# Graph layer with residual and layer norm: ten pieces of applied counts for eleven, base columns fetched in pairs, edge one-hots of 22 columns

**Profiler page.** One profiled execution on the slowest core, in us unless ns is written; L12 is line 12 of the kernel. 1 busy time (PEld: TensorE's weight loads), 2 busy tenths in 40 slices (PEclk: granted clock), 3 DMA queues, 4 the chain that ended last, 5 costly groups with the idle time before them and its releaser, 6 DMA issues.

```text
span 741.9 us, 22864 instructions
## 1 busy us (share of the span) xinstructions
PE 661.5 (89%) x9314; PEld 595.7 (80%) x9314; DVE 609.7 (82%) x1159; ACT 459.0 (62%) x954; POOL 264.9 (36%) x196
## 2 busy tenths in 40 slices
PE   3699977979888899999999999899999999998995
PEld 2477866868878779889889887788889889898895
DVE  7685796859999778899899898588898989888872
ACT  3147797737656556666666765566657657676672
POOL 2212000210443655636546547374365375100000
PEclk9999999979999999999999999999999999999998
DMA  6871624534474645765865464756647647654400
GB/s 194 286 233 43 198 70 145 174 116 163 148 228 154 232 153 197 219 211 180 247 197 174 148 203 156 224 178 214 205 142 267 204 155 248 213 195 155 140 15 18
DMA packets 81511, 130.58 MB, mean 176 GB/s; under 512 B 12100, under 2 KB 25126, under 8 KB 81303
## 3 DMA queue, kind: packets, MB, share of 16 engines
q1 hardware_dynamic: 73230, 115.79, 47.7%
q0 software_dynamic: 7200, 12.39, 6.0%
q10 hardware_dynamic: 974, 0.90, 0.5%
HBM read 125.80 MB, written 3.23 MB: 174 GB/s over the span
## 4 chain that ended last, share of the span: by engine, by line
PE 55%; DVE 8%; issue 3%; ACT 2%; DVEq 0%; ACTq 0%
PE x_ps L801 28%; PE count_ps L789 12%; PE win_ps L678 12%; DVE key_hot L944 2%; PE win_ps L685 2%; DVE row_hot L944 2%; PE misc_ps L813 1%; DVE onehot L910 1%; ACT counts L1530 1%; ACT counts L1535 1%; DVE y L995 0%; DVE sums_e L934 0%; ACT counts L1538 0%; DVEq L921 0%; DVE stats L1016 0%
## 5 line engine op out<-in xcount | busy, mean ns | idle before, releaser
L801 PE MATMUL x_ps<-x_parts,counts 128*125 128x256 f32 x2254 | 392.2, 301 | 10.3 <-ACT counts L1535 9.1
L1538 ACT CAST counts<-count_ps 128x490 fp32r<-128x490 f32 x552 | 321.2, 604 | 116.2 <-PE count_ps L789 110.8
L801 PEld LDWEIGHTS x_ps<-x_parts,counts 128*125 128x125 f32 x2254 | 300.3, 189 | 13.9 <-ACT counts L1535 12.4
L613 POOL DMA_INDIRECT x_gathered<-in_x_dram,x_index x144 | 213.6, 1483 | 235.9 <-PE count_ps L789 188.5
L789 PE MATMUL count_ps<-key_hot,row_hot 125*128 125x98 bf16 x2875 | 217.6, 209 | 20.8 <-ACT counts L1538 12.9
L944 DVE TENSOR_TENSOR row_hot<-iota_bf,row 125x3200 bf16<-125x3200 bf16 x115 | 209.1, 1819 | 25.3 <-PE count_ps L789 16.7
L789 PEld LDWEIGHTS count_ps<-key_hot,row_hot 125*128 125x128 bf16 x2875 | 149.7, 98 | 52.7 <-ACT counts L1538 14.8
L944 DVE TENSOR_TENSOR key_hot<-iota_bf,key 125x2500 bf16<-125x2500 bf16 x115 | 167.1, 1453 | 0.0
L678 PE MATMUL win_ps<-edges,onehot 128*32 128x128 f32 x3232 | 117.0, 283 | 10.3 <-issue 8.0
L678 PEld LDWEIGHTS win_ps<-edges,onehot 128*32 128x32 f32 x3232 | 91.8, 113 | 28.1 <-issue 21.3
L934 DVE TENSOR_TENSOR sums_e<-sums_e,win_ps 128x128 f32 x110 | 31.7, 288 | 66.2 <-PE win_ps L685 31.7
(11 more groups left out here) (218 smaller groups left out, 417.1 us busy)
## 6 DMA issues: line engine op xcount, KB each, us to landing
edges<-in_edge_attr_dram SPq DMA_DIRECT2D x101, 1024.0 KB
resid<-in_x_dram SPq DMA_DIRECT2D x25, 125.0 KB
out_dram<-y SPq DMA_DIRECT2D x25, 125.0 KB
x_gathered<-in_x_dram,x_index POOLq DMA_INDIRECT x144
region<-in_dst_dram ACTq DMA_DIRECT2D x1, 768.0 KB
win_src<-in_src_dram,clipped_int POOLq DMA_INDIRECT x23
x_index<-in_src_dram SPq DMA_DIRECT2D x9, 8.0 KB, 6.2
region<-in_L_gnn_W_node_dram SPq DMA_DIRECT2D x1, 64.0 KB
```

Of the source, the lines that this page charges most:

```text
L613: pool.indirect_dma_start(out=x_gathered[:, i, :], out_offset=None, in_=x[:, :], in_offset=bass.IndirectOffsetOnAxis(ap=x_index[:, k, i:i ...
L801: mm = pe.matmul(x_ps[m % 2][0:PB, h * 2 * D:(h + 1) * 2 * D], counts[h][:, b, :], x_parts[:, b, :, :].rearrange("p k d -> p (k d)"), star ...
L1538: ins = act.copy(counts[h][:, :, at - h * PB:at - h * PB + FILL * 2], nodes)
```

**Starting point.**

| what | us |
|---|---|
| time, median of 3 runs (lowest, highest) | 746.74 (743.5, 747.79) |
| profiled execution, its time | 743.68 |
| profiled execution, span | 741.9 |
| TensorE matmul busy | 661.5 (89%) |
| VectorE busy | 609.7 (82%) |
| ScalarE busy | 459.0 (62%) |
| GpSimd busy | 264.9 (36%) |

**Computes.**

```python
def reference(x, src, dst, edge_attr_128, W_node, b_node, W_edge, b_edge, W_msg, b_msg):
    h = x @ W_node.T + b_node
    e = edge_attr_128 @ W_edge.T + b_edge
    msg = (h[src] + e) @ W_msg.T + b_msg
    s = segment_sum(msg, dst, num_segments=n)
    deg = segment_sum(ones(E), dst, num_segments=n)
    y = x + s / maximum(deg, 1.0)[:, None]
    return (y - mean(y)) / sqrt(var(y) + 1e-5)        # over the 128 features
```

**Change tried.** A half's counts are applied in 10 pieces for 11: after fills 1 to 10, and 15 to 24. VectorE loads both registers of a slot's items before the first addition, and makes a `place` tile between the additions. The one-hots are computed in columns 0 to 21; columns 22 to 31 of the three buffers are zeroed once by GpSimd, and TensorE still reads all 32. The check that every relative destination lies inside the one-hot now asks for 22; where it fails, the kernel runs its slow general path, before and after the change.

```diff
+SPAN = 22
-PIECES = 11
+PIECES = 10
...
+            for k in range(ONEHOT_SLOTS):
+                pool.memset(onehot[:, k, :, SPAN:W], 0.0).then_inc(hot_zeroed, 1)
...
                 pe.wait_ge(onehot_ready, t + 1)
+                if t < ONEHOT_SLOTS:
+                    pe.wait_ge(hot_zeroed, t + 1)
...
-                dve.tensor_tensor(onehot[:, t % ONEHOT_SLOTS, :, :], iota_bf[:, 0:W].rearrange("p (a w) -> p a w", a=1).to_broadcast([P, TILES, W]),
-                                  rel_col[:, :, sup_of[t]:sup_of[t] + 1].to_broadcast([P, TILES, W]), ALU.is_equal).then_inc(onehot_ready, 1)
+                dve.tensor_tensor(onehot[:, t % ONEHOT_SLOTS, :, 0:SPAN], iota_bf[:, 0:SPAN].rearrange("p (a w) -> p a w", a=1).to_broadcast([P, TILES, SPAN]),
+                                  rel_col[:, :, sup_of[t]:sup_of[t] + 1].to_broadcast([P, TILES, SPAN]), ALU.is_equal).then_inc(onehot_ready, 1)
...
-            def add_sums(v):
+            def load_base(v):
                 t, k = item_of[v]
                 if k is None:
-                    at = dve.value_load(base_int[0:1, sup_of[t]:sup_of[t] + 1], min_val=0, max_val=SE_COLS - P)
-                else:
-                    at = dve.value_load(base_x[0:1, k:k + 1], min_val=X_COLS, max_val=X_COLS + X_LONG - P)
+                    return dve.value_load(base_int[0:1, sup_of[t]:sup_of[t] + 1], min_val=0, max_val=SE_COLS - P)
+                return dve.value_load(base_x[0:1, k:k + 1], min_val=X_COLS, max_val=X_COLS + X_LONG - P)
+
+            def add_sums(v, at):
+                t, k = item_of[v]
...
-                for v in items_at[u]:
-                    add_sums(v)
+                places = list(range(placed[0], min(NS, ts[-1] + 1 + (1 if u < LEAD - 1 else 2)))) if ts else []
+                placed[0] += len(places)
+                bases = [load_base(v) for v in items_at[u]]
+                for v, at in zip(items_at[u], bases):
+                    add_sums(v, at)
+                    if places:
+                        make_place(places.pop(0))
                 if n is not None:
                     add_bias(n)
-                while ts and placed[0] < min(NS, ts[-1] + 1 + (1 if u < LEAD - 1 else 2)):
-                    make_place(placed[0])
-                    placed[0] += 1
+                for p in places:
+                    make_place(p)
```

More of the change, by code:

```diff
@@ L371, in gnn_layer @@
         bias_split = sem("bias_split")
+        hot_zeroed = sem("hot_zeroed")
         early_done = sem("early_done")
@@ L1132, in check_order @@
                 link(dve.tensor_scalar(junk, part, 0.0, None, ALU.is_ge))
-                link(dve.scalar_tensor_tensor(junk, part, float(W), junk, ALU.is_lt, ALU.mult, accum_out=inside[:, i:i + 1]))
+                link(dve.scalar_tensor_tensor(junk, part, float(SPAN), junk, ALU.is_lt, ALU.mult, accum_out=inside[:, i:i + 1]))
                 if i == 3:
```

**Predicted.** TensorE was taken to bound the kernel in the steady rounds, its order of fills and pieces setting the pace. From 746.7 us, less 5 for changeovers and 2 for key one-hot waits, plus 1 for ScalarE: 741 us, range 734 to 747.

**After the run.** About level: a run takes 0.37% more time than it did.

| kernel | median us (lowest to highest) | ratio to the kernel before, 95% interval |
|---|---|---|
| before, 42 runs | 743.96 (738.99 to 749.15) | 1 |
| after, 42 runs beside them | 748.93 (738.89 to 754.9) | 1.0037 [1.0019, 1.0055] |
| after, 9 runs beside 16 of before (744.91) on one chip | 747.51 (744.67 to 751.9) | 1.0073 [1.0042, 1.0104] |

The kernel became slower by 0.4 to 0.7%, and 748.9 us lies above the range of 734 to 747. The ratio in the second row leaves out as disturbed 13 of the 42 runs after, those more than 1.5% above the fastest of them, and none of the 42 before, so it rather understates the loss: the medians of all the runs have the ratio 1.0067.

A forecast was written before the change was run, and what follows sets the result against it.

The forecast's parts named there:

- The step that failed: On VectorE, paired register loads and a placement in a wait save a few us more, nearly all becoming idle time.
- The strongest way to the other side: ScalarE can't follow four fills in a row; 0.65 us turns whole into waiting, 23 times, 15 us: 755 us.
- wait at the split: TensorE's wait at the split cast, 8.8 us in all, should stay about the same.
- The sum: Whole kernel: 746.7 - 5 - 2 + 1 = 741 us.
- Ten pieces: TensorE: each half of a round loses one pair of changeovers, 2 x 23 x 0.11 = 5 us.
- one pair of changeovers: TensorE going from fill to blocks and back: 0.11 us left of a 0.77 us slot after fill 0.22 and blocks 0.44.
- 1 us for ScalarE: ScalarE then has four fills close together, which may cost 1 us in all.
- Narrower one-hots: VectorE: 684 ns to some 500 each, 18 us over 101, nearly all becoming idle; 2 us expected back on TensorE.
- TensorE's waits for VectorE's key one-hots: TensorE waited for the key one-hots only 6.5 us, of which 2 us were expected back.
- The starting point: The time before the change from which the sum began, 746.7 us.

**Why the prediction was wrong.**

**The main cause of the measured outcome is the pair of register loads that VectorE now makes in front of the first of two additions, on which the beginning of TensorE's next work already hung.** With the loads put back apart, and nothing else changed, the kernel took 738.4 us (4 runs), a ratio of 0.9858 [0.9796, 0.9921] to the kernel before, where the changed kernel stands at 1.0037 and, in a second comparison, 1.0073: 1.8 to 2.1% of the time before, or 13 to 16 us, between runs on different chips. Compared on one chip, with 11 pieces kept in nine of the rounds, the loads are worth 5.7 us (742.3 with the pair, 736.6 without). In the traces TensorE's wait for the addition went from 1.2 us before to 16.0 after the change, and to 9.4 with the loads apart. It stands in nine rounds, those in which a slot also sums gathered x rows and needs both window banks of the two blocks before it.

**The step that failed** was the sentence that paired loads and a placement in a wait would take a few more microseconds off VectorE, nearly all of it idle time: their price was put at nothing. I counted time of VectorE, as a sum, and did not ask which of its instructions TensorE waits for. A load takes 0.65 us in front of an addition, and two take 1.27; together they save little, and all of it comes after the first addition. Where VectorE comes late and TensorE needs that very addition, as in the nine rounds with gathered rows, the pair is 0.62 us of delay. The prediction never looked at those nine slots, nor at VectorE's additions as a releaser, because the list of waits before had only 1.2 us of them. The timeline before would have shown it: at seven of the nine slots the edge matmuls began 0.54 to 0.55 us after the first addition, just as they did at all nine after the change. The addition already set their beginning; at the slot that was followed in detail TensorE was ready only 0.14 us sooner, too little for the list.

**The strongest way to the other side was the wrong one.** I had named ScalarE, unable to follow four fills in a row. Its wait at the split went from 8.8 to 3.1 us. TensorE did come earlier, but what wasn't ready was VectorE's addition in the slot behind. The shift of 1.05 us there did damage of the kind that I had looked for, at another engine. The sum had this wait at the split as unchanged, plus 1 us: that was wrong too, in the kernel's favour.

**Ten pieces: right in the sum, by luck in part.** I had 5 us from one pair of changeovers less in each half of a round, 0.11 us a pair, less 1 us for ScalarE; ten pieces alone gave 4 us (743.8 beside 747.7 us, ratio 0.9947 [0.9916, 0.9978]). But two things that the sum didn't have stand in it: the waits for the addition rose by 7.1 us, to 8.3, and the wait at the split fell by 5.7, to 3.1. The gain from the changeovers was not measured by itself. With 11 pieces kept only in the nine rounds with gathered rows, the changed kernel fell to 742.3 us (0.9932 [0.9899, 0.9966]) and its wait to 5.5 us; with the loads apart as well, to 736.6 us (0.9837 [0.9777, 0.9897]) and 1.2 us.

**Narrower one-hots: sized right on VectorE, too small for the kernel.** They fell from 684 to 519 ns, 17 us in all; of that I gave the kernel 2 us. Alone they gave 7 to 8 us (739.9 beside 748.3, ratio 0.9902 [0.9869, 0.9934]). I had bounded this by TensorE's waits for VectorE's key one-hots, 6.5 us in all, and that is no bound. With them alone the first addition still released TensorE at three of the nine slots, for seven before; that VectorE is late at fewer meeting points may be part of the way, but by what way the gain comes is open.

**The placement between the additions: nothing that can be told.** Without it the changed kernel took 748.7 us beside 747.5 (ratios 1.0060 and 1.0073).

**The starting point** was 2.7 us too high: the sum began at 746.7, the median of three runs, where 42 runs give 744.0. So 6 us of gain were forecast, and 3 to 5 us of loss measured.

**How the parts add.** Ten pieces -0.5%, one-hots -1.0%, and the kernel with both and the placement, -1.4%: they add up. The paired loads don't: alone in the kernel before, -0.2% [-0.6, +0.2]; on top of everything, with 11 pieces in the nine rounds, +1.0% (0.9837 to 0.9932); with ten, +1.8% or more. So the ten pieces in the nine rounds are not what makes the loads cost time: with 11 there they cost 1.0% too. That the loads alone in the kernel before cost nothing, though their waits for the addition were the same 5.5 us, isn't explained. Nor are all of the 13 us: the waits removed make 6.6, the lower clock (below) perhaps some 3, and the interval of the four runs is wide enough (0.6%, 4.5 us) for the rest.

A third window bank, which would take the wait away from its other side, wasn't tried.

**What to carry to other kernels.**

When work is taken out in front of a meeting point, look at who must be there when the engine comes early, and how late that one is now: subtract its finish from the time at which the engine needs it, also where the list of waits shows nothing. Where the engine begins at the same distance behind the other's work every time (0.54 to 0.55 us here), it is already being released by it, and the slack is zero. Batching small fixed costs on an engine (two register loads at once) saves only if nobody waits for the first of the things behind them; put each load before its own use, or ahead where the engine stands idle anyway. Parts that gain singly may still share one slack, so test a bundle with each part taken out.

**What the runs showed of the hardware.**

**The clock fell after some waits of 2.1 to 2.6 us.** The mean granted clock of the timed runs was 0.981 before (16 runs), 0.971 after the change (9 runs, same chip), and 0.978 with the loads apart (4 runs on another chip, where before had 0.981). Among the 16 runs of before, a clock lower by 0.01 goes with 4.1 us more (least squares); if the clock is the cause of that and not only its companion, the change lost some 4 us this way, an estimate. Single traces don't bear it out: from 200 to 710 us the granted clock fell short of full by 3.4 us before (summed over windows of 5 us), 5.2 after, 6.8 with the loads apart and 8.5 with the loads apart and 11 pieces in the nine rounds, the fastest kernel of all. In the trace after, these stretches follow the longest two of the nine waits, 2.57 and 2.32 us; columns are length, busy us of PE, PEld, DVE, ACT and POOL with instructions, granted clock, DMA share, GB/s:

```profile
232.00:237.00 5.00, 2.43 (x39) 2.25 (x40) 3.67 (x7) 3.85 (x9) 0.00 (x0) 1.00 0.93 308
237.00:242.00 5.00, 5.00 (x83) 4.55 (x84) 4.37 (x6) 1.49 (x4) 0.00 (x0) 0.66 0.82 259
...
530.00:535.00 5.00, 4.65 (x80) 4.20 (x81) 4.75 (x8) 1.15 (x4) 0.00 (x0) 0.66 0.94 301
```

A mean of 0.66 over 5 us is a stretch at 1.2 GHz within one at 2.4 GHz. The first slot behind it, in TensorE's timeline:

```profile
236.96 1.27 PE L684 MATMUL win_ps<-edges,onehot 128*32 128x128 f32 x32 [2.57 <-DVE sums_e L942]
237.93 2.01 PE L684 MATMUL win_ps<-x_gathered,onehot 128*32 128x128 f32 x32
239.87 0.59 PE L795 MATMUL count_ps<-key_hot,row_hot 125*128 125x98 bf16 x5
```

The 64 matmuls took 2.91 us (239.87 - 236.96), where most such slots take 1.89. After a wait of 2.27 us at 328 us, and after five of 1.65 to 1.76, the clock stayed up. At the ninth slot, at 469 us, the wait for the addition was 0.31 us, and one of 2.13 us for gathered rows followed; there the clock fell too (0.82 from 470 to 475 us). The kernel before has such stretches as well, without waits for the addition: 0.79 from 255 to 260 us and 0.71 from 470 to 475. The Trainium skill says on its page "TensorE: Matmul & The Clock Gate", section "HAM oscillation — how this bites in real kernels", that waits between bursts of matmuls let the clock drop, so that the next burst starts slow. The trace agrees for the two longest of the nine waits for the addition; the six of 1.65 to 2.27 us show that it doesn't have to.

**Runs of small matmuls have gaps of their own.** A slot of 64 edge matmuls took 1.89 us at best; in the trace before, 44 of them (one of only 32) took 105.9 us, over 20 above that. Of this the view shows some 8 us as gaps, 0.28 us each on average, that no release ended. In the trace after they took 97.9. What sets the gaps wasn't found.
